# Attention beside a mixture of experts: the routing stage dissolved into the main loop, the projection in quarters

## The chip, the cores and the metric

The kernel runs on one core of one Trainium2 chip. The metric is the device time of one execution in microseconds (us). A core has a matrix engine (TensorE, PE in the trace; PEld is its load of weights), three engines for elementwise work (VectorE, DVE; ScalarE, ACT; GpSimd, POOL), and a fifth, SP, which here only issues transfers. Each engine runs its own list of instructions strictly in order and meets the others at semaphores. An L with a number is a line of the kernel before, unless it is said to be one of the changed kernel.

## What is computed

```python
x  = idx                              # (4, 1024, 256) float32
xn = layernorm(x)
q, k, v = xn @ Wq + bq, xn @ Wk + bk, xn @ Wv + bv   # 16 heads of 16
attn = softmax(causal(q @ k.T / 4)) @ v @ Wo + bo
top, chosen = top_k(xn @ Wr, 2)       # 8 experts, Wr (256, 8)
p = softmax(top)
ffn = sum over e of (silu(xn @ Wg[e]) * (xn @ Wu[e])) @ Wd[e] * p where chosen == e
out = x + attn + ffn
```

## The kernel before

There are three phases, each a block of its own with a barrier of all engines at its end.

`project_phase` goes over the 4096 rows in 8 rounds of 512. In a round TensorE transposes the normalised rows of the round to come (8 transposes, L340), multiplies four units of q and k (6 matmuls of 512 columns each, L358; six because each float32 operand is split into a high and a low part) and four units of v with the router's logits beside it (6 matmuls of 264 columns each, L367). Of each q/k unit three bf16 parts are made: ScalarE makes the first (L203) and the second (L191), VectorE the rest between them (L268), GpSimd the third (L326, 4 in a round). SP stores the parts of a unit to memory (L151), loads one expert's weights per round (L78) and, in rounds 3 and 5, a stack; ScalarE's queue stores the normalised rows (L186). All four q/k units of a round stand ahead of its four v units, on each engine.

A *stack* is what attention reads: the parts of q and k of one group, laid out for the matmuls. A group is one batch and four heads; there are 16. One stack is loaded by `load_stack`, called six times, in 12 transfers of 128 KB on SP's queue (L382).

`route_phase` chooses two experts per token and gives each (token, expert) pair a slot, in a chain of VectorE operations (L449 to L498) with one step on TensorE.

`core_phase` runs attention and the experts in one interleaved program. The order is written out as *slots*: 16 groups of 12 steps of 4 heads make 768, 48 to a group. In each slot TensorE multiplies a tile of scores (L1079) and tiles that only serve the row maxima of a later group (the ring, L1053; VectorE reduces them, L929 and L931); ScalarE takes the exponential (L910); GpSimd masks the diagonal steps, 0 to 3 and 8 to 11 (L833); and TensorE sums a step's products with v two steps later (L1093). Ahead of the first scores the place `first` holds all the maxima of group 0 and the early ones of group 1.

The experts' 72 tiles of 128 pairs are spread over the slots by a table (`expert_slots`, with `FIRST_EXPERT` and `GAP`, in lengths of a group: 9 tiles come to some 1.1 groups, 8 to one). A tile k has these steps: SP loads its ids (L703), GpSimd gathers its rows with them (L780), TensorE turns the rows (L1103), multiplies up in chunks (L1111), turns the inner rows (L1120) and multiplies down (L1126); GpSimd sends the result (L787). The ids come from `slots_scratch`, which 64 scatters of GpSimd fill (L772), the first 24 ahead of group 0. In slot 0 of groups 1 to 10 SP issues a whole stack load, ahead of what else stands in that slot:

```python
for n in range(GROUPS):
    for s in range(NS):
...
        if s == 0 and 0 < n < SPREAD_FROM: ...   # 12 transfers, once scores_done says that the buffer is free
        besides(HG * (NS * n + s) + h)           # load_ids and others, by the tables
```

TensorE's order within a slot is scores, ring, `besides` (the turn of a tile's rows stands there), `besides_late`; the sums of a step end its last slot.

## Time and profile before

| | |
|---|---|
| median of 3 runs | 1012.52 us (1008.93 to 1013.06) |
| the profiled execution | 1014.49 us, its span 1012.7 us |
| mean granted clock of TensorE | 0.938 of 2.4 GHz |
| TensorE busy | 871.6 us (86% of the span) |
| VectorE, ScalarE, GpSimd busy | 607.3, 547.6, 406.3 us |
| barriers | 133.74 (projection ends), 153.8 (routing ends) |
| first scores of group 0 | 190.65 |
| groups with experts | 57.3 to 58.0 us each |

The span is the time from the first to the last instruction of the profiled execution. Busy times are sums over the whole span; the stages have different limits, so a share of the span says little, and the table of stretches does it stage by stage.

### The profile page before, as it was taken

The numbers are of one execution on the slowest core, as the hardware profiler recorded it, in microseconds if no ns is written. First come the engines' busy times: TensorE is split into PE (matmuls) and PEld (weight loads), VectorE is DVE, ScalarE is ACT, GpSimd is POOL, SyncE is SP. The second block draws the span as 40 slices with busy tenths as digits, with TensorE's granted clock in tenths as the row PEclk, the third lists the DMA queues.
The fourth block names the chain that finished last, engine by engine and source line by source line (L and its number), as shares of the span: only waits on it lengthen the run. The fifth ranks groups of instructions, "written<-read, shape, count | busy, mean of one in ns | idle before, by whom it ended". The sixth has DMA issues, their size and how long they took to land.

```text
span 1012.7 us, 16824 instructions
## 1 busy us (share of the span) xinstructions
PE 871.6 (86%) x5074; PEld 470.1 (46%) x5074; DVE 607.3 (60%) x1881; ACT 547.6 (54%) x1272; POOL 406.3 (40%) x494
## 2 busy tenths in 40 slices
PE   4578817898799999999999999999999888989877
PEld 3567701222255555555555555555555333444334
DVE  3555468887566565656556565656556576777323
ACT  4554610366456555555555655555555565666663
POOL 4323417578143433433243333333342334434453
PEclk9897965699899999999999999999999999999997
DMA  7569980013515225161614326161622536563352
GB/s 242 175 204 220 262 220 2 2 22 56 74 38 98 53 63 89 44 103 46 94 48 81 68 55 98 39 100 43 100 53 48 115 96 135 122 142 110 111 156 84
DMA packets 101255, 98.98 MB, mean 98 GB/s; under 512 B 39969, under 2 KB 80161, under 8 KB 101169
## 3 DMA queue, kind: packets, MB, share of 16 engines
q1 hardware_dynamic: 87952, 74.70, 34.3%
q0 software_dynamic: 8992, 19.03, 7.4%
q10 hardware_dynamic: 4224, 4.19, 1.3%
q8 instruction: 43, 0.70, 0.3%
q14 instruction: 44, 0.35, 0.2%
HBM read 63.00 MB, written 34.48 MB: 96 GB/s over the span
## 4 chain that ended last, share of the span: by engine, by line
PE 58%; DVE 7%; ACT 6%; DMA 6%; issue 5%; SPq 2%; POOL 1%; ACTq 0%; DVEq 0%; POOLq 0%
PE ps_gu L1111 13%; PE ps_o L1093 12%; PE ps_s L1079 10%; PE ps_ring L1053 8%; PE ps_gu L1126 7%; DVE masked_out L931 3%; DMA we<-heads_scratch 2%; ACT prob L910 2%; PE ps_ring L1063 2%; PE ps_gu L1161 1%; PE ps_x L1120 1%; ACT slot_out L873 1%; PE ps_x L1103 1%; ACT sx L856 1%; DMA ids<-slots_scratch 1%
## 5 line engine op out<-in xcount | busy, mean ns | idle before, releaser
L910 ACT ACTIVATE prob<-ps_s 128x512 f32<-128x512 f32 (+3 forms) x768 | 364.9, 494 | 326.6 <-PE ps_s L1079 322.0
L931 DVE CUSTOM_DVE_ANT_0 masked_out<-ps_ring,mask_b 128x256 bf16<-128x256 f32 (+3 forms) x512 | 233.6, 488 | 147.1 <-PE ps_ring L1053 138.8
L1079 PE MATMUL ps_s<-q_stack,k_stack 99*128 99x512 bf16 (+3 forms) x768 | 254.1, 338 | 22.5 <-ACT prob L910 17.9
L1053 PE MATMUL ps_ring<-k_stack,q_stack 96*128 96x512 bf16 (+3 forms) x768 | 238.6, 346 | 23.4 <-PEq L387 11.3
L929 DVE TENSOR_REDUCE neg_max<-ps_ring 128x1 f32<-128x512 f32 x256 | 171.6, 688 | 81.0 <-PE ps_ring L1053 75.4
L1111 PE MATMUL ps_gu<-we,sx 128*128 x576 | 172.3, 391 | 12.8 <-ACT sx L856 12.1
L1093 PE MATMUL ps_o<-prob,v_ext 128*32 128x512 f32 (+3 forms) x1536 | 168.9, 513 | 0.1
L1079 PEld LDWEIGHTS ps_s<-q_stack,k_stack 99*128 99x128 bf16 x768 | 74.5, 98 | 151.7 <-ACT prob L910 94.3
L833 POOL TENSOR_SCALAR_AFFINE_SELECT prob<-prob 128x512 f32<-128x512 f32 x128 | 81.4, 641 | 148.9 <-ACT prob L910 148.3
L787 POOL DMA_INDIRECT y_scratch<-slot_out,ids x72 | 72.2, 1002 | 141.4 <-ACT slot_out L873 100.0
L1053 PEld LDWEIGHTS ps_ring<-k_stack,q_stack 96*128 96x128 bf16 x768 | 71.8, 99 | 104.3 <-DVE neg_max L929 29.2
L1111 PEld LDWEIGHTS ps_gu<-we,sx 128*128 128x128 f32 x576 | 95.5, 190 | 48.6 <-issue 35.7
L780 POOL DMA_INDIRECT slot_in<-xn_scratch,ids x72 | 70.1, 973 | 95.8 <-DMA ids<-slots_scratch 56.5
L1126 PE MATMUL ps_gu<-we,sh 128*128 x288 | 80.2, 385 | 0.0
L772 POOL DMA_INDIRECT slots_scratch<-pairs,slot x64 | 62.4, 975 | 17.2 <-issue 15.9
L326 POOL TENSOR_TENSOR part<-rest,part 128x512 bf16<-128x512 f32 x32 | 36.7, 1164 | 81.0 <-ACT part L191 76.7
L1126 PEld LDWEIGHTS ps_gu<-we,sh 128*128 128x128 f32 x288 | 51.7, 189 | 20.9 <-issue 15.1
L1093 PEld LDWEIGHTS ps_o<-prob,v_ext 128*32 128x32 f32 x1536 | 31.0, 109 | 52.3 <-ACT prob L910 26.4
L367 PE MATMUL ps_v<-w_hi,xt_hi 128*128 128x264 f32 x64 | 22.4, 350 | 24.0 <-DVE logits L277 24.0
L873 ACT ACTIVATE slot_out<-ps_gu 128x256 f32<-128x256 f32 x72 | 27.6, 383 | 27.0 <-PE ps_gu L1126 27.0
L953 DVE RECIPROCAL recip<-ps_ring 128x16 f32<-128x16 f32 x32 | 8.2, 258 | 50.3 <-PE ps_ring L1063 50.3
L862 ACT ACTIVATE gate<-ps_gu 128x256 f32<-128x256 f32 x72 | 27.7, 384 | 19.8 <-PE ps_gu L1111 16.8
(157 smaller groups left out, 1014.1 us busy)
## 6 DMA issues: line engine op xcount, KB each, us to landing
parts_scratch<-part SPq DMA_DIRECT2D x32, 384.0 KB, 3.2
q_stack<-parts_scratch SPq DMA_DIRECT2D x96, 128.0 KB, 5.9
k_stack<-parts_scratch SPq DMA_DIRECT2D x96, 128.0 KB, 6.5
we<-y_scratch SPq DMA_DIRECT2D x32, 256.0 KB, 2.8
we<-in_x SPq DMA_DIRECT2D x8, 512.0 KB, 4.6
xn_scratch<-we ACTq DMA_DIRECT2D x8, 512.0 KB, 4.5
we<-in_x SPq DMA_DIRECT2D x32, 128.0 KB, 2.2
out<-we SPq DMA_DIRECT2D x32, 128.0 KB, 1.7
```

Source lines behind the costliest of these rows:

```text
L772: nc.gpsimd.indirect_dma_start(slots_dram, bass.IndirectOffsetOnAxis(ap=m["slot"][:, which, t:t + 1], axis=0), m["pairs"][:, t, which], No ...
L780: nc.gpsimd.indirect_dma_start(x_in[:, r], None, xn_dram, bass.IndirectOffsetOnAxis(ap=ids[:, k % IDS_RING, 0:1], axis=0)).then_inc(x_load ...
L787: nc.gpsimd.indirect_dma_start(y_dram, bass.IndirectOffsetOnAxis(ap=ids[:, k % IDS_RING, 1:2], axis=0), y_out[:, r], None).then_inc(y_sent ...
L833: nc.gpsimd.affine_select(out=block_, in_=block_, compare_op=ALU.is_ge, fill=0.0, base=0, pattern=[[0, HG], [1, P]], channel_multiplier=-1 ...
L910: nc.scalar.activation(prob[:, s % P_SETS, h, :w], ps_s[:, U % S_BANKS, :w], ACT.Exp, scale=SCALE).then_inc(exp_done, 1)
L929: return nc.vector.tensor_reduce(dst, src, AX.X, ALU.max, negate=True)
L931: last = nc.vector.tensor_tensor_reduce(masked_out[:, slot, w * r:w * (r + 1)], src[:, r], m["mask_b"][:, SW - w:], -1.0, -MASKED, ALU.add ...
L1053: last = nc.tensor.matmul(ps_ring[:, slot, w * r:w * (r + 1)], q_stack[:PR, n % STACKS, h + r, P * j:P * (j + 1)], k_stack[:PR, n % STACKS ...
L1079: nc.tensor.matmul(ps_s[:, U % S_BANKS, :w], k_stack[:SR, n % STACKS, h, P * i:P * (i + 1)], q_stack[:SR, n % STACKS, h, first:first + w], ...
L1093: last = nc.tensor.matmul(ps_o[VW * h:VW * (h + 1), first - SW * half:first - SW * half + w], v_ext[:, n % 2, i, h], prob[:, s % P_SETS, h ...
L1111: last = nc.tensor.matmul(ps_gu[:, k % 2, I * side:I * (side + 1)], xt[:, k % 2, c], w_moe[:, e, c, I * side:I * (side + 1)], start=c == 0 ...
L1126: last = nc.tensor.matmul(ps_gu[:, k % 2, :C], ht[:, k % 2, c], w_moe[:, e, c, 2 * I:], start=c == 0, stop=c == KC - 1)
```

## The change

The projection takes its units in turn: a q/k unit, then a v unit, with the transposes of the next round after the second pair; statistics and normalising go tile by tile along with them, and the normalised rows are stored from SP's queue. Only experts 0 to 3 and stack 0 are loaded in the projection. `route_phase` is gone: VectorE chooses at the start of `core_phase`, TensorE counts ranks with 33 small matmuls between the first maxima, and the rest is on GpSimd (`route`, then 20 scatters instead of 24 ahead of group 0, then `find_owners`). Of the place `first` the 12 maxima of group 1 are moved into the slots of group 0's steps 0 to 2. SP loads stacks 1 and 2 and experts 4 to 7 at the start of `core_phase`. The experts start at 2.35 instead of 2.2 group lengths, and the up product is cut into 2 chunks of 512 columns instead of 4 of 256.

```diff
@@ project_phase, TensorE
-                    for u, (q, k) in enumerate(units):
...
-                    for j in range(SUP):
-                        wait(pe, v_ready, SUP * n + j - 1)
...
+            for n in range(NSUP):
...
+                for u, (q, k) in enumerate(units):
...
+                    wait(pe, rest_ready, 4 * n + u - 3)
...
+                    last_mm.then_inc(qk_in_psum, 1)
...
+                    wait(pe, v_ready, SUP * n + u - 1)
...
+                    last_mm.then_inc(v_in_psum, 1)
+                    if u == 1 and n + 1 < NSUP:
+                        transposes(n + 1)
@@ project_phase, SP
-                load_expert(sp, a, n, m["we"][:, n], m["experts_loaded"])
-                if n in (3, 5):
+                    if u == 0 and n + 1 < NSUP:
+                        store_rows(n + 1)
+
+                if n < EXPERTS_EARLY:
...
+                    load_expert(sp, a, n, m["we"][:, n], m["experts_loaded"])
+                if n == EXPERTS_EARLY:
...
+                        load_stack(sp, m, parts_dram, 0, p)
-def route_phase(nc, m, parts_dram):
...
-EARLY_SCATTERS = 24
+EARLY_SCATTERS = 20
+EXPERTS_EARLY = 4
@@ the ring's places
-    for s in [*range(MAX_FROM, NS), *range(MAX_FROM)]:
-        maxima("first", 0, s, range(HG))
-    put("first", "turn", 0)
     for s in range(MAX_FROM, NS):
-        maxima("first", 1, s, range(HG))
+        for h in range(HG):
+            maxima(("first", HG * (s - MAX_FROM) + h), 0, s, [h])
+    for s in range(MAX_FROM):
+        maxima("first late", 0, s, range(HG))
+    put("first late", "turn", 0)
...
+                if n == 0 and s < NS - MAX_FROM:
+                    maxima((n, s, h), 1, MAX_FROM + s, [h])
@@ the table of the experts
-FIRST_EXPERT = 2.2 * GROUP_COUNT
+FIRST_EXPERT = 2.35 * GROUP_COUNT
...
-UP = [expert_slots(v) for v in (0.36, 0.52, 0.68, 0.84)]
+UP = [expert_slots(v) for v in (0.4, 0.76)]
@@ core_phase, SP
+            for n in range(1, STACKS):
+                for part in range(len(Q_PARTS)):
+                    load_stack(sp, m, parts_dram, n, part)
+            for e in range(EXPERTS_EARLY, E):
+                load_expert(sp, a, e, w_moe[:, e], m["experts_loaded"])
...
             max_rows(0)
@@ core_phase, GpSimd
-            values(0)
...
+            def link(ins):
+                chain[0] += 1
+                ins.then_inc(routed, 1)
+                pool.wait_ge(routed, chain[0])
...
+            def fold(to, src, by, op):
+
+                w = src.shape[2] // 2
+                while w > 1:
+                    link(tt(by[:, :, :w], src[:, :, :w], src[:, :, w:2 * w], op))
+                    src, w = by, w // 2
+                link(tt(to, src[:, :, 0], src[:, :, 1], op))
...
+                pool.wait_ge(placed, 1)
+
+                for e in range(E):
+                    last = ts(above[:, e], bound[:], place[:, TILES, e:e + 1], None, ALU.is_lt)
+                link(last)
+                fold(tiles_of[:], above, above, ALU.add)
...
+            route()
             for i in range(EARLY_SCATTERS):
                 scatter(i)
+            find_owners()
@@ core_phase, TensorE
-                last = nc.tensor.matmul(ps_gu[:, k % 2, I * side:I * (side + 1)], xt[:, k % 2, c], w_moe[:, e, c, I * side:I * (side + 1)],
-                                        start=c == 0, stop=c == KC - 1)
+                last = nc.tensor.matmul(ps_gu[:, k % 2], xt[:, k % 2, i], w_moe[:, e, i, :2 * I], start=i == 0, stop=i == KC - 1)
...
+            for u in range(HG * (NS - MAX_FROM)):
+                if 2 <= u < 2 + TILES // HG:
+                    ranks(u - 2)
+                ring(("first", u))
+            ring("first late")
```

What the new table does to one tile of every eight is seen in SP's list. At the boundary of two groups of the kernel before (group 4) three loads of ids stand ahead of the twelve stack loads, and the first one behind them waits for `slot_sent_1`, that is, it belongs to a tile k with k mod 4 = 1:

```order
L703 DMA ids<-slots_scratch 128x2 [waits slot_sent_2]
L703 DMA ids<-slots_scratch 128x2 [waits slot_sent_3]
L703 DMA ids<-slots_scratch 128x2 [waits slot_sent_0]
L382 DMA q_stack<-parts_scratch 16x4x1024 [waits scores_done]
L382 DMA k_stack<-parts_scratch 16x4x1024
...
L703 DMA ids<-slots_scratch 128x2 [waits slot_sent_1]
L703 DMA ids<-slots_scratch 128x2 [waits slot_sent_2]
L703 DMA ids<-slots_scratch 128x2 [waits slot_sent_3]
L697 DMA heads_scratch<-heads_t 128x4x64 [waits heads_ready]
```

At the same boundary of the changed kernel (its L391 is the stack load, L613 the load of ids):

```order
L613 DMA ids<-slots_scratch 128x2 [waits slot_sent_1]
L613 DMA ids<-slots_scratch 128x2 [waits slot_sent_2]
L391 DMA q_stack<-parts_scratch 16x4x1024 [waits scores_done]
L391 DMA k_stack<-parts_scratch 16x4x1024
...
L613 DMA ids<-slots_scratch 128x2 [waits slot_sent_3]
L613 DMA ids<-slots_scratch 128x2 [waits slot_sent_0]
L613 DMA ids<-slots_scratch 128x2 [waits slot_sent_1]
L613 DMA ids<-slots_scratch 128x2 [waits slot_sent_2]
L607 DMA heads_scratch<-heads_t 128x4x64 [waits heads_ready]
```

Four loads of ids stand behind the stacks where three stood, and two ahead where three did: the load that moved is that of a tile with k mod 8 = 7. By the table its steps stand in slots 0 (ids), 3 (gather) and 10 (turn) of the group; in the kernel before, the tile behind the stacks has slots 3, 7 and 17.

GpSimd's list at the start of `core_phase` of the kernel before, where it copies the first v, scatters and comes to the first mask:

```order
L767 COPY v_ext<-v_all 128x32x16
L772 DMA slots_scratch<-pairs,slot 9216x2 x25
L833 AFFINE_SELECT prob<-prob 128x4x128 [waits exp_done]
L772 DMA slots_scratch<-pairs,slot 9216x2 x2
L833 AFFINE_SELECT prob<-prob 128x4x128 [waits exp_done]
```

The same place of the changed kernel, with lines left out in the middle of the chain, which reuses `slot_in` and `slot_out` as room for its tables:

```order
L684 COPY v_ext<-v_all 128x32x16 [waits routed]
L775 TENSOR_SCALAR slot_out<-bound,place 128x32 [waits placed,route_built]
...
L785 TENSOR_TENSOR slot_in<-slot_out 128x256 [waits routed]
L753 TENSOR_TENSOR slot_in<-slot_in 128x32x4 [waits routed]
L787 CAST slot<-total 128x32 [waits routed]
L689 DMA slots_scratch<-pairs,slot 9216x2 x19
L792 TENSOR_SCALAR begun<-number,start 128x72 x8
L796 CAST owner<-number 128x72 [waits routed]
L689 DMA slots_scratch<-pairs,slot 9216x2
L809 AFFINE_SELECT prob<-prob 128x4x128 [waits exp_done]
```

The chain, most of whose operations wait for the one before, now stands ahead of the scatters, and the owners between them and the first mask.

## Rows read from the trace of the kernel before

**Rows 1.** Table of stretches: start:end, length, busy us of each engine, clock, transfers.

```profile
302.50:763.00 460.50, 435.64 (x2633) 248.09 (x2632) 273.60 (x841) 264.17 (x656) 171.45 (x201) 1.00 0.39 70
```

**Rows 2.** Timeline of GpSimd, projection: start, us, what, idle before it and releaser.

```profile
28.93 1.16 POOL L326 TENSOR_TENSOR part<-rest,part 128x512 bf16<-128x512 f32 x1 [17.11 <-ACT part L191]
124.36 1.17 POOL L326 TENSOR_TENSOR part<-rest,part 128x512 bf16<-128x512 f32 x1 [4.19 <-issue]
133.77 0.58 POOL L413 IOTA order<- 128x256 f32 x1 [4.31 <-POOLq L83]
```

**Rows 3.** Table of stretches, two rounds of the projection.

```profile
43.69:58.04 14.35, 11.46 (x59) 10.11 (x58) 7.90 (x23) 7.86 (x15) 4.56 (x4) 0.88 0.61 202
115.06:124.36 9.30, 8.80 (x49) 7.50 (x49) 4.80 (x13) 4.93 (x8) 4.63 (x5) 1.00 1.08 180
```

**Rows 4.** Timeline of TensorE, round 0: q/k and v matmuls, spacing of their starts.

```profile
21.46 0.39 PE L358 MATMUL ps_qk<-xt_hi,w_lo 128*128 128x512 f32 x1
23.56 0.40 PE L358 MATMUL ps_qk<-xt_hi,w_lo 128*128 128x512 f32 x1
24.79 0.29 PE L367 MATMUL ps_v<-w_hi,xt_lo 128*128 128x264 f32 x1
26.01 0.28 PE L367 MATMUL ps_v<-w_lo,xt_hi 128*128 128x264 f32 x1
```

**Rows 5.** Timeline of GpSimd: first and 25th scatter, first mask.

```profile
154.57 1.07 POOL L772 DMA_INDIRECT slots_scratch<-pairs,slot  x1 [0.17 <-issue]
185.24 0.97 POOL L772 DMA_INDIRECT slots_scratch<-pairs,slot  x1 [0.30 <-issue]
194.62 0.64 POOL L833 TENSOR_SCALAR_AFFINE_SELECT prob<-prob 128x512 f32<-128x512 f32 x1 [8.42 <-ACT prob L910]
```

**Rows 6.** Timeline of VectorE: choice of experts (14 operations), group 1's 12 early maxima.

```profile
135.99 0.42 DVE L449 TENSOR_REDUCE top<-logits 128x32 f32<-128x256 f32 x1 [6.01 <-POOL upper L420]
141.69 0.18 DVE L460 TENSOR_TENSOR gap<-top 128x32 f32<-128x32 f32 x1
182.96 8.27 DVE L929 TENSOR_REDUCE neg_max<-ps_ring 128x1 f32<-128x512 f32 x12 [0.24 <-DVE max_part L944]
```

**Rows 7.** Chain that ended last, first tile: start, us, what.

```profile
254.65 7.70 DMA slots_scratch<-pairs,slot
268.60 9.94 DMA ids<-slots_scratch
279.33 2.76 DMA slot_in<-xn_scratch,ids
```

**Rows 8.** First tile's turn on TensorE (timeline), and the stretches around it.

```profile
272.54 0.69 PE L1103 MATMUL ps_x<-ident,slot_in 128*128 128x128 f32 x2 [5.70 <-DMA slot_in<-xn_scratch,ids]
270.00:275.00 5.00, 2.38 (x9) 1.48 (x9) 0.78 (x4) 1.26 (x4) 0.00 (x0) 0.55 1.05 129
275.00:280.00 5.00, 5.00 (x34) 1.80 (x33) 1.01 (x9) 1.00 (x4) 0.67 (x1) 0.77 0.48 41
```

**Rows 9.** Timelines at a boundary, group 5: SP, GpSimd's gather, TensorE (score, two turns).

```profile
432.03 0.38 PE L1079 MATMUL ps_s<-q_stack,k_stack 99*128 99x512 bf16 x1
432.44 0.32 SPq L382 DMA_DIRECT2D q_stack<-parts_scratch  x1
437.99 1.37 SPq L703 DMA_DIRECT2D ids<-slots_scratch  x3
445.98 0.38 PE L1103 MATMUL ps_x<-ident,slot_in 128*128 128x128 f32 x2
449.39 0.97 POOL L780 DMA_INDIRECT slot_in<-xn_scratch,ids  x1 [4.91 <-DMA ids<-slots_scratch]
454.14 0.38 PE L1103 MATMUL ps_x<-ident,slot_in 128*128 128x128 f32 x2
```

**Rows 10.** The page's costliest groups: the up product.

```profile
L1111 PE MATMUL ps_gu<-we,sx 128*128 x576 | 172.3, 391 | 12.8 <-ACT sx L856 12.1
```

**Rows 11.** All loads of ids, issue to landing.

```profile
DMA to landing us min/median/max: 1.8/2.8/11.0
```

More of the change, by code:

```diff
@@ L115, in project_phase @@
         slices = [slice(0, C), slice(C, 2 * C), slice(2 * C, WO)]
-        def rounds(engine, body):
-            body(0, False)
-            with engine.Fori(1, NSUP // 2 - 1) as it:
-                body(it, False)
-            body(NSUP // 2 - 1, True)
         @block.sync
@@ new lines, in lo, with remainder @@
+                nc.vector.tensor_tensor(xt_lo[:, n % 2], ps_xt[:], xt_hi[:, n % 2].bitcast(F32), ALU.subtract).then_inc(lo_ready, 1)
+            def remainder(n, u):
+                q, k = units[u]
+                dve.wait_ge(part0_ready, 4 * n + u + 1)
+                wait(dve, part2_ready, 4 * (n - 1) + u + 1)
+                nc.vector.scalar_tensor_tensor(out=rest[:, q, k], in0=ps_qk[:, q, k],
+                                               scalar=m["qk_bias"][:, q, k:k + 1], in1=part[:, n % 2, 0, q, k],
+                                               op0=ALU.add, op1=ALU.subtract).then_inc(rest_ready, 1)
@@ L288, in _ @@
             low_weights(3)
             dve.wait_ge(bias_loaded, 16 * 4)
-            rounds(dve, body)
+            scales(2)
+            for n in range(NSUP):
+                for u in range(len(units)):
+                    if u == 2 and n + 1 < NSUP:
+                        lo(n + 1)
+                    remainder(n, u)
+                    values(n, u)
+                    if n + 3 < NSUP:
+                        statistics(n + 3, u)
+                if n + 3 < NSUP:
+                    scales(n + 3)
@@ L824, in _, with find_owners @@
+            def find_owners():
+                for e in range(E):
+                    last = ts(begun[:, :, e], number[:], start[:, 3, e:e + 1], None, ALU.is_ge)
+                link(last)
+                fold(number[:], begun[:], begun, ALU.add)
+                link(ts(number[:], number[:], -1.0, None, ALU.add))
+                nc.gpsimd.tensor_copy(m["owner"][:], number[:]).then_inc(owners_ready, 1)
+            route()
             for i in range(EARLY_SCATTERS):
                 scatter(i)
+            find_owners()
@@ L1190, in besides_late, with ranks @@
                         down(places[slot], c, experts[places[slot]])
-            ring("first")
+            def ranks(i):
+                if i == 0:
+                    pe.wait_ge(route_built, 3)
+                    pe.wait_ge(chosen_ready, 1)
+                    nc.tensor.matmul(ps_place, upper[:], chosen[:], start=True, stop=False)
+                for t in range(HG * i, HG * (i + 1)):
+                    last = nc.tensor.matmul(ps_place[:, t + 1:], ones[:], chosen[:, t:t + 1].broadcast_to([P, TILES - t, E]),
+                                            start=False, stop=t == TILES - 1)
+                last.then_inc(ranked, 1)
+            for u in range(HG * (NS - MAX_FROM)):
+                if 2 <= u < 2 + TILES // HG:
+                    ranks(u - 2)
+                ring(("first", u))
+            ring("first late")
             pe.sem_inc(values_done, P_SETS)
```

400 lines of the change are left out of this document (184 added, 216 removed).

## The prediction, made before the changed kernel ran

> **What bounds the kernel now.** I read the table of stretches first, then TensorE's own rows in each. Over the stretch in which attention and experts run together TensorE is busy 435.64 of 460.50 us at the full clock [rows 1]: there it is the bound, and every us in which it stands idle is a us of the span. Before that stretch it isn't. In the projection GpSimd's third part marks the rounds: the first of 8 begins at 28.93, the last at 124.36, and the next phase at 133.77 [rows 2]. A round in the middle takes 14.35 us, of which TensorE works 11.46, VectorE 7.90, ScalarE 7.86 and GpSimd 4.56; one near the end takes 9.30 with TensorE at work for 8.80 of them [rows 3]. So the usual round waits: its four q/k units all come before its four v units, and each kind of unit leaves the engines behind it idle in turn. From the barrier at 133.77 to the first scores nothing is bound by TensorE either; there a chain of small VectorE operations sets the end [rows 6], and then GpSimd's scatters, one every 1.28 us [rows 5].
>
> The third place to look is the queue of SP at a group's boundary. Twelve stack loads are issued from 432.44 on, and the three loads of ids behind them at 437.99; the gather that needs the first of these waits until 449.39 [rows 9]. In this kernel that costs nothing: TensorE comes to the rows of that tile at 454.14, some 2 us after they landed [rows 9]. Only the first tile of all is late: TensorE stands idle for 5.70 us [rows 8].
>
> **The projection.** Per round TensorE has 24 q/k matmuls at 0.233 us (21.46 to 23.56 in 9 steps) and 24 v matmuls at 0.122 (24.79 to 26.01 in 10 steps) [rows 4], together 8.5, and 8 transposes of about 1. With q/k and v units taken in turn each unit's copies lie beside the other kind's matmuls, and 9.5 per round follows, close to the 9.30 that a round already shows [rows 3]. The other engines fit below it (7.9, 7.9, 4.6). Transfers come near: a round stores four times 384 KB of parts and 512 KB of rows and loads up to 768 KB of an expert, 2.8 MB, and 202 GB/s at a share of 0.61 [rows 3] is 331 at most, hence 8.5 us. Seven rounds from the first third part to the last take 95.4 now [rows 2] and 66.5 then: -28.9. The first third part comes at 28.93, after GpSimd idled 17.11 [rows 2], because ScalarE and VectorE first normalise whole rounds ahead; in the new order the first quarter's three copies follow its first unit directly. The 14 q/k matmuls ahead of 21.46 ran at about twice the spacing, so the first unit ended at about 18, and the third part could begin at about 21 to 22: -7 (0 to -9). The tail of 9.4 up to the barrier stays. Together **-36**, between -27 and -39.
>
> **Routing.** One barrier and about 20 us of routing stage go (133.77 to the first scatter at 154.57). What comes back lies on GpSimd: the choice stays on VectorE and takes 6 us (135.99 to 141.69 [rows 6]); the ranks are 33 small matmuls between the first maxima and end at about 14; then some 36 small operations on GpSimd, most of them linked by a wait. No row has such a chain on GpSimd. VectorE's are 0.44 apart, 13 steps from 135.99 to 141.69 [rows 6]; half of that and twice that per operation give 8 and 32 us, and I take 12.5, nearer the low end, since most of the operands are of 32 columns or fewer where VectorE's have 256. Placed at +14, routed at +26.5; 20 scatters at 1.28 [rows 5] end at +52, the owners at +57, and the first mask of a score tile is done from about +58 after the barrier. Before, it stands at 194.62, which is +60.9 [rows 5]. So the 20 us taken out of the path are paid for by GpSimd's queue: the scatters, too, are as many as before (64), 44 instead of 40 of them inside the groups. The 12 moved maxima (8.27 us on VectorE [rows 6], so far in the shadow of the transfer of the maxima's rows) now lie in group 0's first three steps, but there the sums wait for GpSimd's mask anyway; were that cover gone, they would cost up to 8. The second group's end, the last scatter and the first ids move together. Then the first ids again lie behind twelve stack loads (9.94 us in the queue after 7.70 of the last scatter [rows 7]), so that first stall of 5.7 stays and may grow to 8. Sum for routing: **0**, between -6 and +6; a slower chain on GpSimd adds up to 15 beyond that, a case the range only half takes in.
>
> **Up-projections in two chunks.** The same columns with half the weight loads; TensorE waits 12.1 us in all for the copied rows at this line [rows 10], and some of that goes because the first chunk stands later behind its copy. On the other side the gate comes a slot later. Half of the 12.1 is taken, less a little for the gate; the ends are all of it gone, with 2 us for the weight loads, and half as much again. **-5**, between -12 and +6.
>
> **The ids behind the stacks.** The new first slot of the experts (2.35 instead of 2.2 group lengths) moves every tile's steps against the group boundaries. Before, of the ids loads at a boundary the last one ahead of the stacks feeds the tile that TensorE turns in slot 8 of the new group, and the first one behind them the tile of slot 17. After, the order of SP's rows has a tile's ids in slot 0, behind the twelve loads, its gather in slot 3 and its turn in slot 10. This holds for tiles 7, 15, ... 63, that is at eight boundaries, groups 3 to 10. In the trace the gather behind the stacks starts at 449.39 and its rows take 2.76 us [rows 7], so they are there at 452.15, which is 20.1 after the score of the slot ahead of the boundary (432.03 [rows 9]). When is TensorE at slot 10? It now takes 13.95 from that score to the turn in slot 8 (445.98 [rows 9]); the expert pieces between are the same in number (eight half-wide up chunks, four down, two turns of the inner rows), plus one turn of rows and two short score slots, about 0.7: 14.6. So TensorE, which takes its program in order, would stand for 20.1 - 14.6 = 5.5 us. What follows is also known: the one such wait of 5.70 us ends at 272.54, and the granted clock is 0.55 from 270 to 275 and 0.77 from 275 to 280 [rows 8]. At the lower level, 1.2 GHz, it was for (1 - 0.55) x 5 / 0.5 = 4.5 us of the one and 2.3 of the other; about 2 of these still fell in the wait, so some 4.8 us of work ran at half speed, and half of that is lost: 2.4. Eight times 7.9 is **+63**. The ends: 3 us with no loss of clock, +24; 9 a time, +72. GpSimd's masks hide nothing here: the gather in slot 3 also holds up the masks behind it, but the first sum that needs one comes after slot 15.
>
> Two pages bear on this, and the sum doesn't need them. The Trainium skill, TensorE: Matmul & The Clock Gate, section "HAM oscillation — how this bites in real kernels", describes a kernel in which a wait for a transfer at each tile makes every next tile start at the low clock; the one stall here agrees (5.70 us, then 0.55). The Trainium skill, DMA: Bandwidth & Descriptors, section "Queues, rings and completion order", says that each engine takes the descriptors of its ring in order, but that completion is not first in, first out per issuing engine; a small load of ids could by this be done ahead of larger ones, which is the second rival below and would give its 972 instead of 1034. The 9.94 us that the ids took behind the stacks [rows 7] speak for the queue.
>
> **Sum.** -36 + 0 - 5 + 63 = +22 on the profiled execution's own 1014.49, so 1036.5; that execution is 2.0 above the median of 1012.52, hence **1034**.
>
> **The rivals.**
> - *The stall is there, but about half.* If TensorE reaches slot 10 later than I think (each group's first ten slots 2.5 us longer, as where it waits for exponentials), the wait is 3 us and the clock may hold: 8 x 3 to 8 x 5, +24 to +40 instead of +63, so 995 to 1011, with the clock lost now and then about 1010. Speaks for it: GpSimd waits in the same stretch, and its masks come late. Against it: at the boundary shown TensorE is busy nearly throughout.
> - *No stall: faster.* The ids land as quickly as they do alone, 1.8 at the least and 2.8 in the median [rows 11], or SP issues the load ahead of the stacks. Then -36 + 0 - 5 = -41 remain: 972. It decides at the point where the ids land less than 11.4 us after the first stack load (14.6 less the gather's 2.8 and the 0.4 from the score to that load). Against it: 449.39, 17 us after that load [rows 9], and the order of SP's rows.
> - *The projection is bound by its transfers.* If rows, parts and experts on one SP queue keep the round at 11.5, the gain there is 20 instead of 36, with the stalls 1050. For it: 8.5 of 9.5 us. Against it: the four experts are moved out of rounds 4 to 7.
> - *The routing doesn't leave the path at all, and GpSimd's chain takes 32 us:* then the first mask comes at +78, 17 later than before, and the time is 1051. For it: no row of such a chain. I count this with the case before.
>
> **How the numbers follow.** Forecast with eight full stalls, 1018 to 1046: 0.60. Half stalls, 990 to 1018: 0.15. No stall, about 972: 0.15. Slow projection or routing with stalls, about 1050: 0.10. The range that leaves out the no-stall case and the far end of the last is 992 to 1052. What a measurement of this kernel can tell from no change is about 0.5%, 5 us: 1007 to 1017.5. Slower: the forecast, the last case and a little of the half stalls, 0.72. Same: half of the half stalls, 0.08. Faster: the no-stall case and the rest, 0.20.
>
> **What the new profile would show.** GpSimd's third parts 9.5 apart and the barrier at about 98; the first mask about 58 after it; in groups 3 to 10 an idle of about 5 us of TensorE ahead of the turn of the rows, released by the transfer of the gathered rows, with a dip of the granted clock behind it and groups of about 65 us where they took 57.5; on GpSimd a wait for ids of over 8 us in each. If these idles are missing, the forecast is wrong by some 60 us; if they are there with rounds of 12 or more, it is the first term.

## The result and the profile after

The changed kernel takes 1009.58 us in the median of 15 runs (999.78 to 1014.11), the kernel before 1013.77 in the median of its 15 (1008.93 to 1018.29): a ratio of 0.9949 with a 95% interval of 0.9924 to 0.9974. It is half a per cent faster; 2% slower was forecast. The profiled execution took 1008.34 us with a span of 1006.6, against 1014.49 and 1012.7 before.

One correction to the text ahead of the prediction: by the kernel's table the diagonal steps that GpSimd masks are 0 to 3 and 5 to 8, not 8 to 11. No step of the prediction rests on it.

Three marks stand in both traces: GpSimd's first instruction behind the barrier, and the first scores of step 9 in groups 2 and 10. The tables of stretches between them (start:end, length, then busy us and instructions of PE, PEld, DVE, ACT and POOL, granted clock, share of the transfers, GB/s), first of the kernel before:

```profile
133.77:302.30 168.53, 128.21 (x650) 43.23 (x651) 123.60 (x404) 66.75 (x151) 89.02 (x104) 0.80 0.27 47
302.30:762.79 460.49, 435.63 (x2633) 248.09 (x2632) 273.60 (x840) 264.17 (x656) 171.44 (x201) 1.00 0.39 70
762.79:1012.70 249.91, 215.80 (x1345) 98.58 (x1343) 144.09 (x448) 148.01 (x347) 98.62 (x141) 0.94 0.45 113
```

and of the changed kernel:

```profile
99.86:262.15 162.29, 127.44 (x653) 41.80 (x654) 112.90 (x367) 65.67 (x147) 101.64 (x149) 0.80 0.37 69
262.15:755.27 493.12, 445.13 (x2377) 212.00 (x2376) 269.71 (x840) 259.60 (x656) 170.31 (x200) 0.96 0.35 65
755.27:1006.60 251.33, 214.85 (x1341) 98.01 (x1339) 146.65 (x450) 148.82 (x352) 100.23 (x144) 0.95 0.44 114
```

| stretch | before | after | difference |
|---|---|---|---|
| projection, to the barrier | 133.77 | 99.86 | -33.9 |
| barrier to step 9 of group 2 | 168.53 | 162.29 | -6.2 |
| eight groups with experts | 460.49 | 493.12 | +32.6 |
| the rest | 249.91 | 251.33 | +1.4 |
| span | 1012.7 | 1006.6 | -6.1 |

The -6.2 is not the routing's. Up to the first scores of group 2 the two kernels take nearly the same, 126.36 and 126.77 us from the barrier. The difference lies between there and step 9 of that group (first the kernel before, then the changed one):

```profile
260.13:302.30 42.17, 34.32 (x209) 16.90 (x206) 21.14 (x79) 19.68 (x50) 12.49 (x17) 0.92 0.42 64
226.63:262.15 35.52, 30.60 (x181) 12.12 (x178) 19.83 (x77) 17.95 (x45) 10.45 (x14) 0.95 0.37 67
```

The experts begin 0.15 group lengths later, so TensorE has less to do there (30.60 us instead of 34.32), and the first tile's rows hold it up for 3.42 us instead of 5.70.

So the change is two that cancel: 34 us gained in the projection, 33 lost where nothing was meant to change. In the lost part TensorE's busy time is 9.5 us longer with 256 fewer instructions, and the granted clock is 0.96 where it was 1.00.

In the projection GpSimd's third parts of rounds 2 and 3 begin 9.4 us apart, and the last come after a wait (the timeline of GpSimd in the changed kernel; its L341 answers to L326, [rows 2]):

```profile
40.44 1.18 POOL L341 TENSOR_TENSOR part<-rest,part 128x512 bf16<-128x512 f32 x1 [1.55 <-ACT part L199]
49.81 1.17 POOL L341 TENSOR_TENSOR part<-rest,part 128x512 bf16<-128x512 f32 x1 [1.55 <-ACT part L199]
91.25 2.28 POOL L341 TENSOR_TENSOR part<-rest,part 128x512 bf16<-128x512 f32 x2 [6.63 <-ACT part L199]
99.86 0.58 POOL L758 IOTA slot_in<- 128x256 f32 x1 [1.13 <-POOLq L83]
```

At the start of the main loop the chain on GpSimd begins when the ranks are there, and ends with the first scatter 12.0 us later; the last row is the first mask, 57.9 us after the barrier, where it was 60.9 [rows 5]:

```profile
113.13 2.70 POOL L775 TENSOR_SCALAR slot_out<-bound,place 128x32 f32<-128x32 f32 x8 [11.14 <-ACT place L825]
125.17 1.13 POOL L689 DMA_INDIRECT slots_scratch<-pairs,slot  x1 [0.29 <-POOL slot L787]
149.36 0.96 POOL L689 DMA_INDIRECT slots_scratch<-pairs,slot  x1 [0.30 <-issue]
157.76 0.65 POOL L809 TENSOR_SCALAR_AFFINE_SELECT prob<-prob 128x512 f32<-128x512 f32 x1
```

The boundary of group 4, which answers to the one of group 5 in [rows 9], in the timelines of TensorE, SP and GpSimd:

```profile
338.83 0.38 PE L1099 MATMUL ps_s<-q_stack,k_stack 99*128 99x512 bf16 x1
339.24 0.32 SPq L391 DMA_DIRECT2D q_stack<-parts_scratch  x1
344.79 1.86 SPq L613 DMA_DIRECT2D ids<-slots_scratch  x4
345.02 0.63 POOL L809 TENSOR_SCALAR_AFFINE_SELECT prob<-prob 128x512 f32<-128x512 f32 x1 [3.81 <-ACT prob L890]
355.50 0.97 POOL L697 DMA_INDIRECT slot_in<-xn_scratch,ids  x1 [9.85 <-DMA ids<-slots_scratch]
358.24 0.69 PE L1123 MATMUL ps_x<-ident,slot_in 128*128 128x128 f32 x2 [4.88 <-DMA slot_in<-xn_scratch,ids]
```

The gather in slot 3 waits 9.85 us for ids that stand behind the stacks, and TensorE stands 4.88 us ahead of the turn in slot 10. The granted clock in that idle and in the two stretches behind it (the table of stretches, [rows 8] before):

```profile
353.36:358.24 4.88, 0.00 (x0) 0.00 (x0) 1.53 (x6) 0.47 (x2) 2.42 (x3) 0.82 0.11 27
358.24:363.00 4.76, 4.76 (x20) 1.94 (x21) 0.93 (x8) 1.38 (x5) 2.78 (x4) 0.50 0.26 88
363.00:368.00 5.00, 5.00 (x28) 2.31 (x26) 1.99 (x6) 2.13 (x6) 2.18 (x3) 0.97 0.18 39
```

After the idle TensorE works at 1.2 GHz for 4.8 us. The table of TensorE's waits (what waited, for what, us in total, times, longest) has nine such idles; the first, of 3.42 us, is that of the first tile, and the other eight stand in groups 3 to 10, between 3.73 and 5.29 us, 35.9 together:

```profile
PE ps_x L1123 <- DMA slot_in<-xn_scratch,ids: 39.3, 9, 5.3
```

### The profile page after: what moved, and what is told of

Same layout as the page of the kernel before. It is cut to its first block, busy times and chain, and to the rows that moved or that the text cites. A ratio compares the mean times of both kernels' runs of the same rounds, so it can differ in the third digit from the quotient of the medians.

```text
span 1006.6 us, 16040 instructions
## 1 busy us (share of the span) xinstructions
PE 868.9 (86%) x4817; PEld 422.5 (42%) x4817; DVE 593.8 (59%) x1846; ACT 540.5 (54%) x1272; POOL 419.9 (42%) x542
## 4 chain that ended last, share of the span: by engine, by line
PE 52%; DMA 17%; DVE 6%; ACT 5%; issue 4%; SPq 3%; POOL 1%; POOLq 0%; DVEq 0%; ACTq 0%
PE ps_o L1113 12%; PE ps_gu L1130 10%; PE ps_s L1099 10%; PE ps_ring L1073 8%; DMA ids<-slots_scratch 8%; PE ps_gu L1144 5%; ACT prob L890 3%; DMA y_scratch<-slot_out,ids 3%; DMA we<-heads_scratch 2%; DMA slot_in<-xn_scratch,ids 2%; DVE masked_out L911 2%; PE ps_ring L1083 2%; SPq L391 2%; PE ps_gu L1181 2%; DVE neg_max L909 1%
## 5 line engine op out<-in xcount | busy, mean ns | idle before, releaser
L1099 PE MATMUL ps_s<-q_stack,k_stack 99*128 99x512 bf16 (+3 forms) x768 | 258.0, 343 | 33.4 <-ACT prob L890 16.0
L1113 PE MATMUL ps_o<-prob,v_ext 128*32 128x512 f32 (+3 forms) x1536 | 174.3, 528 | 0.0
L1130 PE MATMUL ps_gu<-we,sx 128*128 x288 | 153.8, 615 | 4.1 <-ACT sx L836 4.1
L689 POOL DMA_INDIRECT slots_scratch<-pairs,slot x64 | 61.9, 968 | 17.2 <-issue 16.6
L1123 PE MATMUL ps_x<-ident,slot_in 128*128 128x128 f32 x144 | 29.7, 289 | 40.7 <-DMA slot_in<-xn_scratch,ids 39.3
L1144 PEld LDWEIGHTS ps_gu<-we,sh 128*128 128x128 f32 x288 | 49.5, 189 | 32.4 <-issue 27.2
L1130 PEld LDWEIGHTS ps_gu<-we,sx 128*128 128x128 f32 x288 | 50.9, 197 | 20.0 <-issue 9.0
L341 POOL TENSOR_TENSOR part<-rest,part 128x512 bf16<-128x512 f32 x32 | 37.2, 1167 | 49.7 <-ACT part L199 49.7
L1113 PEld LDWEIGHTS ps_o<-prob,v_ext 128*32 128x32 f32 x1536 | 31.2, 110 | 58.3 <-issue 33.9
L836 ACT ACTIVATE sx<-ps_x 128x256 f32<-128x256 f32 x72 | 27.9, 387 | 41.3 <-PE ps_x L1123 41.3
L1123 PEld LDWEIGHTS ps_x<-ident,slot_in 128*128 128x128 f32 x144 | 19.4, 146 | 54.6 <-DMA slot_in<-xn_scratch,ids 41.8
```

Of the source, the lines that this page charges most:

```text
L689: nc.gpsimd.indirect_dma_start(slots_dram, bass.IndirectOffsetOnAxis(ap=m["slot"][:, which, t:t + 1], axis=0), m["pairs"][:, t, which], No ...
L1099: nc.tensor.matmul(ps_s[:, U % S_BANKS, :w], k_stack[:SR, n % STACKS, h, P * i:P * (i + 1)], q_stack[:SR, n % STACKS, h, first:first + w], ...
L1113: last = nc.tensor.matmul(ps_o[VW * h:VW * (h + 1), first - SW * half:first - SW * half + w], v_ext[:, n % 2, i, h], prob[:, s % P_SETS, h ...
L1130: last = nc.tensor.matmul(ps_gu[:, k % 2], xt[:, k % 2, i], w_moe[:, e, i, :2 * I], start=i == 0, stop=i == KC - 1)
L1144: last = nc.tensor.matmul(ps_gu[:, k % 2, :C], ht[:, k % 2, c], w_moe[:, e, c, 2 * I:], start=c == 0, stop=c == KC - 1)
```

## The experiments

Theory: the eight late tiles cost an idle and a slow restart each, because their ids stand behind twelve stack loads; and the rest of a group became shorter than forecast, by the up product in two chunks. Rivals: the wait is not that of the queue, the clock isn't what costs, or another part of the change shortens the group. Each ratio is to the kernel before, run on the same chip beside it, with its 95% interval. A group's length below is the stretch from step 9 of group 2 to that of group 10, over 8; it is 57.6 us in the kernel before and 61.6 in the changed one. It comes from the one profiled execution of a run; the times are medians of 4 to 15.

### What makes the turn wait

**Half a hundredth in the table.** The changed kernel with one number changed:

```diff
-FIRST_EXPERT = 2.35 * GROUP_COUNT
+FIRST_EXPERT = 2.345 * GROUP_COUNT
```

> The changed kernel with the experts' first slot at 2.345 instead of 2.35 group lengths; nothing else. By its table the first tile behind the stack loads then has its ids in slot 4, its gather in slot 9 and its turn in slot 18 of the group, and the tile before it has its ids in slot 47, ahead of the stack loads. Theory: the eight idles of 3.7 to 5.3 us on TensorE ahead of the turn of rows, and the low clock behind them (about 2 us each), come from ids queued behind the stacks, so eight times 4.5 and 2 go: about 957 us, between 950 and 965. First rival: only the idle counts, the clock doesn't: about 974. Second rival: the tile of the next slots takes over the wait, or another wait ends at the same place: 1000 to 1010.

Measured: 993.05 us, 0.9746 (0.9689 to 0.9803); groups of 59.8. Neither 957 nor 1009: the ids no longer wait, but eight idles of 2.65 to 3.44 us remain. The timelines of GpSimd and TensorE at one boundary, stacks issued from 395.98 on:

```profile
401.97 0.63 POOL L809 TENSOR_SCALAR_AFFINE_SELECT prob<-prob 128x512 f32<-128x512 f32 x1 [4.02 <-ACT prob L890]
402.76 0.97 POOL L697 DMA_INDIRECT slot_in<-xn_scratch,ids  x1 [0.16 <-issue]
412.34 0.69 PE L1123 MATMUL ps_x<-ident,slot_in 128*128 128x128 f32 x2 [3.44 <-DMA slot_in<-xn_scratch,ids]
```

The gather starts without waiting for ids, behind the mask of step 0, and its rows land some 9.5 us later beside the stack loads (8.9 to 9.5 at the eight boundaries), where [rows 7] has 2.76 with the stacks done. So the second half of my mechanism was missing: not only the ids, the rows too are late while a stack comes in.

**The ids ahead of the stacks.** Slots as in the changed kernel:

```diff
+                    early = s == 0 and 0 < n < SPREAD_FROM and HG * NS * n in IDS_LOAD
+                    if early:
+                        load_ids(IDS_LOAD[HG * NS * n])
                     if s == 0 and 0 < n < SPREAD_FROM:
...
-                        besides(HG * (NS * n + s) + h)
+                        if not (early and h == 0):
+                            besides(HG * (NS * n + s) + h)
```

> The changed kernel with its slots as they are (2.35), but in slot 0 of a group with a stack load SP issues the ids load of that slot ahead of the twelve transfers. Theory (the queue behind the stacks makes the wait): the ids land at the boundary, the gather in slot 3 is ready and the turn in slot 10 doesn't wait; about the time of the run with 2.345, 950 to 965 us. Rival (the steps of that tile are simply too close together in their slots, or the gather's own transfer of rows is slowed by the stack loads): the wait stays, 995 to 1010.

Measured: 972.3 us, 0.9567 (0.9515 to 0.9619), 7 us above the range of the theory; groups of 57.1. The queue is the main cause: the idle falls from 4.5 to 1.4 us (0.74 to 2.09). What is left is again the rows' transfer (8.5 to 9.7 us), the half of the rival that came true. The granted clock over the eight groups is 1.00.

**The gather one slot earlier.**

```diff
-FIRST_EXPERT = 2.35 * GROUP_COUNT
+FIRST_EXPERT = 2.335 * GROUP_COUNT
```

> The changed kernel with the experts' first slot at 2.335 group lengths. The tile ahead of the stacks then has its ids in slot 47, its gather in slot 2 and its turn in slot 9; the first tile behind them ids 4, gather 8, turn 17. In the run at 2.345 the gather stood in slot 3, which is behind GpSimd's mask of step 0, and its rows took 9.5 us beside the stack loads. Theory: the gather of slot 2 is issued ahead of that mask, some 4 us sooner, no idle is left ahead of the turns, the clock stays up, and a group takes 55.6 us as in the kernel before with two chunks: 1009.6 - 8 x 6.0 = 961, between 954 and 968. Rival: the rows' transfer still ends behind the stack loads, as at 2.345: 985 to 997.

Measured: 968.23 us, 0.9531 (0.9477 to 0.9585); groups of 56.0, one idle of 1.1 us ahead of a turn in all of them. By the table this tile's gather moved from slot 3 to slot 2, which stands ahead of the mask of step 0 on GpSimd, and its turn stayed in slot 9; some other steps moved by a slot as well. It is worth 3.8 us a group.

**The stacks spread.** The changed kernel at its own 2.35:

```diff
-SPREAD_FROM = 11
+SPREAD_FROM = 1
```

> The changed kernel with its slots at 2.35, and the stack loads of groups 1 to 10 spread as those of the later groups are: two transfers of 128 KB in each of a group's first six steps instead of twelve in slot 0. Theory: the ids of slot 0 stand behind two transfers instead of twelve and the gather of slot 3 runs beside little, so the turn in slot 10 doesn't wait: 957 to 967. Rival (the 1.5 MB are the cost, wherever they stand, or SP's waits on the scores now hold the later ids): 985 to 1005.

Measured: 957.79 us, 0.9429 (0.9386 to 0.9472); groups of 55.2 and no wait for ids or rows in them. This run has the same slots and chunks as the changed kernel and only lacks the collision, so it is the measure of it: 61.64 - 55.22 = 6.4 us a group, 51 in eight; 4.5 of it is the idle, 1.9 what follows it. The profiled execution is its fastest (948.81 us), but the two runs below that spread the stacks too have the same groups of 55.2.

**The kernel before with its stacks spread.** The same edit in the kernel before:

> The kernel before with the stack loads of groups 1 to 10 spread over six steps. Theory: no tile of it waits behind the stacks but the first, so it gains nothing in the groups and at most the first idle of 5.7 us and its slow restart, 0 to 8 us: 1007 to 1014. Rival (stack loads in one piece slow every group by their traffic): 15 us faster or more.

Measured: 1016.07 us, 0.9975 (0.994 to 1.001); groups of 57.6 as without it. Stack loads slow gathers here too: nine gathers of the kernel before take 6.9 to 9.0 us for their rows, and none in this run more than 4.3. But apart from the first tile's no turn waits for them, and the twelve transfers in one piece cost at most 0.6%.

### What the idle costs beyond itself

32 transposes of the identity, overwritten at once, ahead of the wait of the eight late turns of the changed kernel; the wait for the place that they write (`h_copied`) moves ahead of them:

```diff
+                wait(pe, h_copied, k - 1)
+                if k % 8 == 7 and k < 64:
+                    for i in range(32):
+                        nc.tensor.transpose(ps_x[:, i % 2 * P:(i % 2 + 1) * P], m["ident"][:], m["ident"][:])
                 pe.wait_ge(x_loaded[r], 16 * (k // MOE_RING + 1))
-                wait(pe, h_copied, k - 1)
```

> The changed kernel (2.35, stacks in one piece) with 32 transposes of the identity, some 3.5 us of work whose result is overwritten, ahead of the wait of the eight late turns. Only the time is of interest: nothing of the computation is left out. Theory: the ids behind the stacks set when the turn can go on, so the idle shrinks from 4.5 to about 1 us and the group isn't longer; and the granted clock falls because TensorE stands idle, so it stays up now and the 1.5 us a group that the slow restart costs come back: 8 x 1.5 = 12 us faster than the changed kernel, 995 to 1001. Rival (the clock isn't what costs): 1008 to 1012, or up to 1020 where the added work delays the turn.

Measured: 1004.52 us, 0.9896 (0.9842 to 0.9951), slower than expected and overlapping the changed kernel's 0.9949 (0.9924 to 0.9974): by the time the gain isn't shown. The eight groups of the trace show it: the idle is 1.1 us in the mean, groups take 60.4 instead of 61.6, the granted clock over them is 0.99 instead of 0.96, and behind the wait it stays up (table of stretches, the same 5 us behind three of the turns):

```profile
362.13:367.00 4.87, 4.78 (x34) 1.99 (x35) 0.94 (x9) 1.77 (x6) 3.66 (x6) 1.00 0.25 82
422.51:427.40 4.89, 4.80 (x35) 2.00 (x36) 0.96 (x9) 1.77 (x6) 3.64 (x6) 1.00 0.24 80
482.39:487.30 4.91, 4.82 (x35) 2.02 (x36) 0.98 (x9) 1.77 (x6) 3.60 (x6) 1.00 0.22 73
```

TensorE that worked up to the turn goes on at 2.4 GHz; TensorE that stood for 4.88 us went on at 1.2. The slow restart is worth 1.2 us a group here, 9.5 in eight. The way from the barrier to step 9 of group 2 took 169.1 us in this execution and 162.3 in the changed kernel's; TensorE waited 17.2 us there for the rows of the maxima, which the edit doesn't touch, and 12.3 in the other. So in this execution most of the gain is lost again ahead of the groups. The Trainium skill, TensorE: Matmul & The Clock Gate, section "HAM oscillation — how this bites in real kernels", tells of matmuls that start at the low clock after each wait for a transfer; these two sets of rows agree with it.

### The shorter rest of a group

Four chunks in the changed kernel, two in the one before, each at the places of the other. The diff of the first (the second is its reverse):

```diff
-UP = [expert_slots(v) for v in (0.4, 0.76)]
+UP = [expert_slots(v) for v in (0.36, 0.52, 0.68, 0.84)]
...
-                last = nc.tensor.matmul(ps_gu[:, k % 2], xt[:, k % 2, i], w_moe[:, e, i, :2 * I], start=i == 0, stop=i == KC - 1)
+                last = nc.tensor.matmul(ps_gu[:, k % 2, I * side:I * (side + 1)], xt[:, k % 2, c], w_moe[:, e, c, I * side:I * (side + 1)],
+                                        start=c == 0, stop=c == KC - 1)
```

> The changed kernel with the up product in four chunks of 256 columns at the places of the kernel before. Theory: two chunks of 512 columns save TensorE some 0.26 us a tile (171.0 to 153.8 us at this line is the hint), 72 tiles, so this run is 15 to 20 us slower: 1025 to 1030. Rival (the shorter rest of a group comes from the later gate or from work that catches up during the idle): 1005 to 1014.

> The kernel before with nothing changed but the up product, two chunks of 512 columns at the places of the changed kernel. Theory: 15 to 20 us faster than the kernel before, about 995. Rival: within 4 us of the kernel before, about 1013.

Measured: the changed kernel with four chunks 1017.93 us, 1.0018 (0.9985 to 1.0052), 0.7% above the changed kernel where 15 to 20 us were expected, with the same 61.6 us a group in the trace (that of its fastest execution, 1008.29). The kernel before with two chunks 1002.65 us, 0.982 (0.9753 to 0.9887), and groups of 55.6 instead of 57.6. Two runs of one edit that don't agree. The turn in slot 10 can't come sooner than its rows, so what two chunks save ahead of it would be waited away; but the traces show nothing to wait away, as TensorE reaches slot 10 14.8 us after the score ahead of the boundary with two chunks and 14.4 with four. The waits of the eight turns, with two chunks and with four (table of waits over the eight groups):

```profile
PE ps_x L1123 <- DMA slot_in<-xn_scratch,ids: 35.9, 8, 5.3
PE ps_x L1123 <- DMA slot_in<-xn_scratch,ids: 39.0, 8, 5.5
```

To see it without that wait, four chunks at 2.335:

> The same slots (2.335) with the up product in four chunks of 256 columns. Theory: where no idle absorbs it, the cut into four costs 2 us a group, 16 to 18 in all, as it did on the kernel before: 975 to 981. Rival (the cut is worth nothing with the changed kernel's order, as the run with four chunks at 2.35 suggested, 8 us): within 5 us of the run with two chunks.

Measured: 973.82 us, 0.9604 (0.9548 to 0.966), against 0.9531 with two chunks; groups of 56.2 and 56.0. So it is not the wait: at 2.335 the cut is worth 0.1 us a group by the trace, where it is 2.0 in the kernel before (by the times 0.7%, with intervals that overlap, and 1.8% of the whole). That left the slots. The kernel before at 2.335, and the changed kernel with four chunks at 2.325, which has the same place within a group as 2.2:

```diff
-FIRST_EXPERT = 2.2 * GROUP_COUNT
+FIRST_EXPERT = 2.335 * GROUP_COUNT
```

> The kernel before with the experts' first slot at 2.335 instead of 2.2 group lengths and nothing else. Theory (the slots alone, that is the gap between the copy of the rows and the first up chunk in them, are worth most of what two chunks are worth): a group of 56.2 us instead of 57.6, so the eight groups take 11 us less; the experts end 1/8 group later, so the whole is 5 to 12 us faster. Rival (it is the cut into two chunks that counts): groups of 57.5, 0 to 3 us slower or faster.

> The changed kernel with four chunks at 2.325, where each step of a tile has the same slot within a group as in the kernel before. Theory (slots): groups of 57.5 us as before, 10 us above the run with four chunks at 2.335, 980 to 988. Rival: groups of 56.2 as at 2.335, 971 to 977.

Measured: the kernel before at 2.335 takes 999.7 us, 0.9816 (0.9774 to 0.9857), a larger gain than the 5 to 12 us expected, with groups of 56.2 (11 us in eight) as the theory has it. The changed kernel at 2.325 with four chunks takes 982.11 us, 0.966 (0.9623 to 0.9698), with groups of 57.8; by the ratios that is 6 us above four chunks at 2.335, where 10 were expected (in its trace the eight groups are 13 us longer and the rest behind them 8 us shorter). The stretch of the eight groups in the tables of both:

```profile
301.23:750.93 449.70, 433.14 (x2633) 249.58 (x2632) 270.98 (x840) 260.99 (x656) 171.98 (x201) 1.00 0.40 72
```

```profile
267.43:729.53 462.10, 435.86 (x2633) 248.43 (x2632) 273.31 (x840) 264.17 (x656) 170.69 (x201) 1.00 0.39 70
```

| us a group | four chunks | two chunks |
|---|---|---|
| slots as at 2.2 | 57.6; 57.8 in the changed kernel | 55.6 |
| slots as at 2.335 | 56.2 in both kernels | 56.0 |
| slots as at 2.35, stacks spread | not run | 55.2 |

The kernel before stood at the one place in this table that is dear: four chunks in the slots of 2.2. Either of the two edits takes most of it away, and both together take little more. In the eight groups the waits for the copied rows go from 10.8 us to 2.6 with the chunks (those for exponentials from 9.0 to 11.2), but stay at 10.8 with the slots, where it is the waits for exponentials that fall, to 1.6; TensorE's busy time falls in both, from 435.6 to 430.3 and 433.1. At the changed kernel's own 2.35 the share of each is open: four chunks ran there only with the stalls, in groups of the same length.

### The start

**The projection alone**, in the kernel before; what that projection no longer loads is loaded in the routing stage (the projection's own lines are left out here):

```diff
...
-            for part in range(len(Q_PARTS)):
-                load_stack(sp, m, parts_dram, 2, part)
+            for n in range(1, STACKS):
+                for part in range(len(Q_PARTS)):
+                    load_stack(sp, m, parts_dram, n, part)
+            for e in range(EXPERTS_EARLY, E):
+                load_expert(sp, a, e, m["we"][:, e], m["experts_loaded"])
```

> The kernel before with the changed kernel's projection alone; stacks 1 and 2 and experts 4 to 7, which that projection no longer loads, are loaded in the routing stage. Theory: the 34 us by which the barrier came earlier are a gain by themselves: 978 to 984. Rival: the loads put off collide with the start of the main loop and give back 10 or more: 990 to 1005.

Measured: 988.01 us, 0.9712 (0.9658 to 0.9766). Its barrier is at 98.56, so 35 us are gained, and some 9 given back: the routing stage now ends when SP has issued its 36 transfers, at 127.1. Rows of SP, whose issues take 0.43 us at first, 1.9 to 3.0 from the 29th on and 0.7 at the end, and of GpSimd behind the barrier:

```profile
109.86 0.43 SPq L78 DMA_DIRECT2D we<-in_Wg  x1
111.86 2.27 SPq L78 DMA_DIRECT2D we<-in_Wu  x1
116.10 2.95 SPq L78 DMA_DIRECT2D we<-in_Wg  x1
125.95 0.66 SPq L78 DMA_DIRECT2D we<-in_Wd  x1
127.13 0.61 POOL L780 COPY v_ext<-v_all 128x512 f32<-128x512 f32 x1 [26.38 <-POOLq L396]
```

With no barrier behind them the same loads hold up less: the changed kernel comes from its barrier to step 9 of group 2 in 162.3 us, this one in 177.4, though the two differ in the routing as well.

**Group 1's early maxima ahead of the first scores again**, on the run with the spread stacks:

```diff
     put("first late", "turn", 0)
+    for s in range(MAX_FROM, NS):
+        maxima("first late", 1, s, range(HG))
...
-                if n == 0 and s < NS - MAX_FROM:
-                    maxima((n, s, h), 1, MAX_FROM + s, [h])
```

> The run with the spread stacks with group 1's 12 early maxima put back ahead of the first scores. Theory (in group 0 the first sums wait for GpSimd's mask, which is done at 156.2 there, and TensorE with the moved maxima comes at 157.7): within 3 us of that run, 955 to 961. Rival (the moved maxima were on the path for their 8.3 us): 947 to 951.

Measured: 951.87 us (951.16 to 953.42), 0.936 (0.9324 to 0.9397), against 0.9429 (0.9386 to 0.9472) with the maxima moved. The intervals just overlap; by the ratios it is 7 us faster, and the fastest kernel of this study. The time lies in neither of the two ranges, 1 us from the rival's. In the traces the way from the barrier to step 9 of group 2 is only 1.6 us shorter (158.3 and 160.0), and the first tile's rows make all of that: TensorE waits 0.7 us for them instead of 3.5. TensorE waits for GpSimd's mask in group 0 only here, with the maxima ahead (table of waits, from the barrier to 200):

```profile
PE ps_s L1099 <- DMA q_stack<-max_part: 5.8, 1, 5.8
PE ps_o L1113 <- POOL prob L809: 3.2, 1, 3.2
```

With the maxima moved it never does. The first sum starts 15.6 us after the first scores and 1.4 us after the mask is done in the run with the spread stacks, and 2.7 us after it in the changed kernel. So the cover that the prediction counted on is not there: the moved maxima delay the first sum, from 59.0 us behind the barrier to 60.2 and 61.2. What that is worth in the end these traces don't say, as the one with the maxima moved is of that run's fastest execution, 9 us under its median. Where the rest of the 7 us is, if it is there, stays open.

**Experts 4 to 7 behind the rows of the maxima** on SP's queue:

```diff
-            for e in range(EXPERTS_EARLY, E):
-                load_expert(sp, a, e, w_moe[:, e], m["experts_loaded"])
...
             max_rows(0)
+            for e in range(EXPERTS_EARLY, E):
+                load_expert(sp, a, e, w_moe[:, e], m["experts_loaded"])
```

> The run with the spread stacks with experts 4 to 7 loaded behind the maxima's rows of group 0 instead of ahead of them on SP's queue. Theory: the rows land some 1 to 3 us sooner, but the first sums still wait for GpSimd's mask and the maxima: within 3 us of that run, 955 to 961. Rival (the 10.7 us that the first scores wait for the rows are on the path): 947 to 951.

Measured: 960.06 us, 0.943 (0.9381 to 0.9478), no difference from 0.9429. But the rows landed no sooner: in its trace the first scores wait 13.4 us for them instead of 10.7 and start 47.3 us behind the barrier instead of 44.5. So this run doesn't show what the wait is worth. By the traces it is on the path, as the first sum follows the first scores by the same 15.6 us in both and waits for no mask.

## Why the prediction was wrong, point by point

- **Projection, -36.** Right: -33.9. Rounds are 9.4 us apart where 9.5 was forecast, the first third part is at 21.5 (21 to 22). The two us missing are at the end: in round 7 ScalarE waits 5.78 us for a store of parts, and GpSimd 6.63 for ScalarE. The load of stack 0 stands ahead of these stores in SP's queue, which would explain it; no run moves it.
- **Routing, 0.** Right in its size, +0.4 up to the start of group 2, and its pieces were sized well: the chain on GpSimd 12.0 us (12.5), the first mask at +57.9 (+58). But the mask doesn't set the end, as the forecast has it. The sums of group 0 wait for no mask; TensorE, with the moved maxima in its way, brings the first one at +61.2, 2.7 us after the mask is done. That the term came out is in part luck. The stall of the first tile is 3.42 us and not 5.7 to 8.
- **The ids behind the stacks, +63.** The mechanism was right: eight idles, in groups 3 to 10, behind the gather that waits for ids behind twelve stack loads, with a low clock after it. The size was off: 51 by the run with spread stacks. The idle is 4.5 in the mean and not 5.5: the rows are there 19.2 us after the score and not 20.1, as I had taken the one boundary of [rows 9] for all eight (they range from 19.3 to 20.4 in the kernel before), and TensorE is there after 14.8 and not 14.6; and what follows it is 1.9 by that run and 1.2 by the run with the transposes, not 2.4, which came from the longer idle of 5.70 us.
- **Up product in two chunks, -5.** This is the step that failed, as a term of the sum: the groups without their idle take 55.2 us instead of 57.6, 19 less in eight, and -12 was its farther end. I priced half of one wait [rows 10], and gave the new slots no price of their own beyond the ids. The runs show that the kernel before was slow by some 2 us a group at just its own combination of slots and chunks: the chunks alone are worth 16 us in the eight groups there, the slots of 2.335 alone 11, both 12. So the new slots were a gain and a loss at once. How the 19 at 2.35 are shared stays open.
- The sum: -34 - 6 + 51 - 19 + 1 = -7, beside +22. The error of 29 us is 14 from the two chunks and the slots, 12 from the size of the stalls and 6 from the stretch up to step 9 of group 2, with 3 the other way from the projection and the tail. With a sum of terms that cancel, errors of 10 us in each decide the sign. The time of 1009.58 is the one that the first rival gives (990 to 1018), but not by its mechanism: TensorE reached slot 10 nearly as forecast, 14.5 to 15.2 us after the score ahead of the boundary.
- Of the other rivals, a projection bound by its transfers (rounds of 11.5) and a chain of 32 us on GpSimd are refuted by the rows above. The one without stalls, 972, did not happen, but it is near what the runs without them give (957.8 to 972.3).

## What to carry to other kernels

A table that places steps in slots has cliffs: 2.345 and 2.35 move each step by a slot at most and differ by 2.0% of the time, 2.335 and 2.35 by 4.2%. When such a number moves, list per queue what newly stands behind a long transfer, on both hops (the ids and the rows that they fetch), and find the same kernel with the bulk transfer spread: two transfers a step instead of twelve at once were worth 5% here. And where a change is a sum of large terms of both signs, the terms taken as small need a row too.

## What the runs showed of the hardware

- A gather on GpSimd's queue is slowed by transfers that SP issued: rows of 128 KB took 6.0 to 9.7 us beside a stack load and 2.8 without; in the kernel before, spreading the stacks brought the longest from 9.0 to 4.3. The Trainium skill, DMA: Bandwidth & Descriptors, section "Queues, rings and completion order", has each of the 16 transfer engines take turns between the queues that have work for it, which agrees.
- An issue on SP took 0.43 us, but up to 2.95 from the 29th transfer in a row on, and the barrier behind them waited for the issues.
- A chain of operations on GpSimd, each of which waits for the one before, took about 0.27 us a link for 7 columns and 0.80 for 256 (118.11 to 118.38 and 119.56 to 120.36 in the changed kernel's timeline). VectorE's operations of 256 columns start 0.46 us apart (136.44 to 136.90 in the kernel before).
